# A recommendation tower on one core: four neighbouring quads innermost in the transposed embeddings

### Which function is being tuned?

```python
e = jnp.stack([tbl_0[ids[:, 0]], ..., tbl_25[ids[:, 25]]], axis=1)   # 2048 x 26 x 128, f32
combined = jnp.concatenate([e, r_dense_x[:, None, :]], axis=1)       # 2048 x 27 x 128
interact = jnp.einsum('bfd,bgd->bfg', combined, combined)
z = interact[:, _TRIU_I, _TRIU_J]                                    # 351 pairs of features
h = jnp.concatenate([z, r_dense_x], axis=1)
h = jnp.maximum(h @ W_top1 + b_top1, 0.0)                            # 479 -> 512
h = jnp.maximum(h @ W_top2 + b_top2, 0.0)                            # 512 -> 256
y = h @ W_top3
```

### What does the change do?

`embT` held, for a tile and a quad, the parts, the four rows and 32 feature slots, slot innermost. It now holds blocks of four quads with the quad innermost: the four words of one feature slot lie side by side. Copies of picks and of the dense feature write four words in a row where they wrote single words 32 apart, and turned groups write four slots of four words. The gram matmuls read both operands at a step of four words. The host reorders `ids`, `picked_ids` and a second copy of the dense input to match; the order of the output is as before.

```diff
-        embT = sb("embT", [P, TPI, QUADS, 2, 4, FPAD], F32R)
+        embT = sb("embT", [P, 2, TPI, QB, 4, FPAD, QI], F32R)     # QI = 4, QB = QUADS // QI
...
-                sp.dma_start(feat[:], dense_x[i]).then_inc(s_feat, 16)
+                sp.dma_start(feat[:], dense_quads[i]).then_inc(s_feat, 16)
...
                     mm = pe.matmul(products.rearrange("p (s r g) -> p r s g", s=4, r=2),
-                                   embT[:, t, q, HIGH].rearrange("d s f -> d (s f)"),
-                                   embT[:, t, q, :, :, 0:GSLOTS], start=True, stop=True)
+                                   embT[:, HIGH, t, q // QI, :, :, q % QI].rearrange("d s f -> d (s f)"),
+                                   embT[:, :, t, q // QI, :, 0:GSLOTS, q % QI], start=True, stop=True)
...
-            return embT[:, t, :, part, :, slots[0]:slots[-1] + 1].rearrange("d q s f -> d s q f")
+            return embT[:, part, t, :, :, slots[0]:slots[-1] + 1].rearrange("d b s f q -> d (b s) f q")
...
-            return embT[:, :, :, part, :, NGA].rearrange("d t q s -> d t s q")
+            return embT[:, part, :, :, :, NGA].rearrange("d t b s q -> d (t b s) q")
...
-            return group_ps[...][:, 0:k * P].rearrange("d (f s q) -> d s q f", f=k, s=4)
+            return group_ps[...][:, 0:k * P].rearrange("d (f x q) -> d x f q", f=k, q=QI)
...
-                copy(embT.rearrange("d t q r s f -> d r s (t q) f")[:, :, :, :, NGA + 1 + k],
-                     group_ps[n % 2].rearrange("d (r s x) -> d r s x", r=2, s=4)).then_inc(s_out, 1)
+                copy(embT.rearrange("d r t b s f q -> d (r t b s) f q")[:, :, NGA + 1 + k, :],
+                     group_ps[n % 2].rearrange("d (x q) -> d x q", q=QI)).then_inc(s_out, 1)
```

More of the change, by code:

```diff
@@ L36 @@
 QPS = QUADS // STEPS
+QI = 4
+QB = QUADS // QI
 GSN = TPI * STEPS
@@ L161, with dlrm_tower @@
 ZPAD = (KC - 1) * P
-def dlrm_tower(nc, dense_x, ids, picked_ids, tables, w1_pairs, w1_dense, b1, w2, b2, w3, out):
+def dlrm_tower(nc, dense_x, dense_quads, ids, picked_ids, tables, w1_pairs, w1_dense, b1, w2, b2, w3, out):
     B = ids.shape[0]
@@ L524, in turned_slots @@
             slots = T_GROUPS[g]
-            return embT[:, t, :, part, :, slots[0]:slots[-1] + 1].rearrange("d q s f -> d s q f")
+            return embT[:, part, t, :, :, slots[0]:slots[-1] + 1].rearrange("d b s f q -> d (b s) f q")
         def feat_slot(part):
-            return embT[:, :, :, part, :, NGA].rearrange("d t q s -> d t s q")
-        feat_view = feat.rearrange("d (t s q) -> d t s q", t=TPI, s=4)
+            return embT[:, part, :, :, :, NGA].rearrange("d t b s q -> d (t b s) q")
+        feat_view = feat.rearrange("d (x q) -> d x q", q=QI)
         def turned_group(order, t, g):
             k = len(T_GROUPS[g])
-            return group_ps[group(order, "turn", t, g) % 2][:, 0:k * P].rearrange("d (f s q) -> d s q f", f=k, s=4)
+            return group_ps[group(order, "turn", t, g) % 2][:, 0:k * P].rearrange("d (f x q) -> d x f q", f=k, q=QI)
         @block.scalar
@@ L710, in _ @@
             dve.wait_ge(s_zpad, 1)
-            zeros = z[:, NPAIRS:NPAIRS + FPAD - FEATS]
+            zeros = z[:, NPAIRS:NPAIRS + (FPAD - FEATS) * QI]
             zeros = bass.AP(tensor=zeros.tensor, offset=zeros.offset, ap=[
-                list(zeros.ap[0]), [0, TPI * QUADS * 2 * 4], [1, FPAD - FEATS]])
-            copy(embT.rearrange("d t q r s f -> d (t q r s) f")[:, :, FEATS:FPAD], zeros).then_inc(s_pads, 1)
+                list(zeros.ap[0]), [0, 2 * TPI * QB * 4], [1, (FPAD - FEATS) * QI]])
+            copy(embT.rearrange("d r t b s f q -> d (r t b s) (f q)")[:, :, FEATS * QI:], zeros).then_inc(s_pads, 1)
             for k in range(OH_BUFS):
@@ L794 @@
     w1 = np.asarray(inputs["W_top1"])
+    quads = np.asarray(inputs["ids"]).reshape(-1, TPI, 4, QB, QI, SPARSE).transpose(0, 1, 3, 2, 4, 5)
+    dense = np.asarray(inputs["r_dense_x"]).reshape(-1, NB, D)
     arrays = {
-        "dense_x": np.asarray(inputs["r_dense_x"]).reshape(-1, NB, D).transpose(0, 2, 1),
-        "ids": inputs["ids"],
-        "picked_ids": np.asarray(inputs["ids"]).reshape(-1, TPI, 4, QUADS, SPARSE)[..., PICKED].transpose(
-            0, 4, 2, 1, 3).reshape(-1, NP_, NB),
+        "dense_x": dense.transpose(0, 2, 1),
+        "dense_quads": dense.reshape(-1, TPI, 4, QB, QI, D).transpose(0, 5, 1, 3, 2, 4).reshape(-1, D, NB),
+        "ids": quads.reshape(-1, SPARSE),
+        "picked_ids": quads.reshape(-1, NB, SPARSE)[..., PICKED].transpose(0, 2, 1),
         **{f"tbl_{f}": inputs[f"tbl_{f}"] for f in range(SPARSE)},
@@ L809 @@
     out = nc.dram_tensor("y", (arrays["ids"].shape[0], 1), F32, kind="ExternalOutput").ap()
-    dlrm_tower(nc, ap["dense_x"], ap["ids"], ap["picked_ids"], [ap[f"tbl_{f}"] for f in range(SPARSE)],
+    dlrm_tower(nc, ap["dense_x"], ap["dense_quads"], ap["ids"], ap["picked_ids"], [ap[f"tbl_{f}"] for f in range(SPARSE)],
                ap["w1_pairs"], ap["w1_dense"], ap["b1"], ap["w2"], ap["b2"], ap["w3"], out)
```

### What did one profiled run look like?

How to read it: one execution, slowest core, us unless ns; L and a number is a source line. 1 busy time by engine, 2 the same in 40 slices (tenths; PEclk the granted TensorE clock), 3 DMA queues, 4 the chain that set the end, 5 groups by cost and what they waited for, 6 DMA issues and landing times.

```text
span 422.3 us, 7676 instructions
## 1 busy us (share of the span) xinstructions
PE 349.9 (83%) x2284; PEld 311.4 (74%) x2284; DVE 309.0 (73%) x997; ACT 275.4 (65%) x590; POOL 293.0 (69%) x303
## 2 busy tenths in 40 slices
PE   0567686897989799898989799889989799838786
PEld 0567576896778797897789788888789777736685
DVE  5577577885899569986998579976998589514860
ACT  2545666656886588668876678569865677506852
POOL 6777777777777777777777777777777777773000
PEclk9958955999999989999999899999999899969999
DMA  7963273233224232333223322313223322211000
GB/s 218 254 149 102 62 210 105 54 111 106 64 52 114 55 103 62 70 99 101 62 57 109 103 63 54 109 52 105 62 66 96 106 63 55 52 51 44 0 2 0
DMA packets 19764, 35.94 MB, mean 85 GB/s; under 512 B 8917, under 2 KB 11485, under 8 KB 19748
## 3 DMA queue, kind: packets, MB, share of 16 engines
q0 software_dynamic: 9472, 19.42, 18.9%
q1 hardware_dynamic: 10276, 16.32, 12.9%
HBM read 35.70 MB, written 0.01 MB: 85 GB/s over the span
## 4 chain that ended last, share of the span: by engine, by line
PE 37%; ACT 17%; POOL 15%; issue 11%; DVE 11%; DMA 8%; SPq 2%; POOLq 0%; DVEq 0%; ACTq 0%
POOL emb L356 14%; PE group_ps L399 12%; PE gram_ps L434 8%; PE mlp_ps L457 8%; ACT grams L539 7%; ACT embT L539 6%; PE group_ps L413 5%; DMA w_sb<-tbl 4%; DMA emb<-tbl,idx 4%; DVE grams L735 3%; DVE grams L726 3%; DVE onehot L690 2%; ACT pids L545 2%; PE mlp_ps L466 1%; SPq L294 1%
## 5 line engine op out<-in xcount | busy, mean ns | idle before, releaser
L356 POOL DMA_INDIRECT emb<-tbl,idx x288 | 283.6, 985 | 88.3 <-issue 86.5
L539 ACT ACTIVATE embT<-group_ps 128x512 fp32r<-128x512 f32 (+1 forms) x142 | 106.8, 789 | 92.0 <-PE group_ps L399 58.2
L539 ACT ACTIVATE grams<-gram_ps 32x216 f32<-32x216 f32 x336 | 114.3, 340 | 24.7 <-DVE grams L735 11.5
L690 DVE TENSOR_SCALAR onehot<-pids 125x256 fp32r<-125x256 f32 x480 | 111.1, 302 | 14.0 <-PE group_ps L399 8.5
L434 PE MATMUL gram_ps<-embT 128*128 128x224 f32 x512 | 91.7, 317 | 12.7 <-ACT grams L539 8.0
L399 PE MATMUL group_ps<-onehot,table_hi 125*128 125x256 f32 x480 | 76.2, 305 | 26.2 <-DVE table_lo L697 12.6
L434 PEld LDWEIGHTS gram_ps<-embT 128*128 128x128 f32 x512 | 74.0, 211 | 28.0 <-ACT grams L539 11.5
L399 PEld LDWEIGHTS group_ps<-onehot,table_hi 125*128 125x128 f32 x480 | 66.3, 204 | 30.5 <-issue 16.5
L707 DVE TENSOR_TENSOR embT<-group_ps,embT 128x512 fp32r<-128x512 f32 (+1 forms) x82 | 50.4, 636 | 50.6 <-ACT embT L539 50.0
L726 DVE COPY grams<-gram_ps 32x216 f32<-32x216 f32 x176 | 67.3, 385 | 17.0 <-PE gram_ps L434 12.7
L413 PE MATMUL group_ps<-ident,emb 128*128 128x128 f32 x296 | 49.6, 299 | 25.9 <-DMA emb<-tbl,idx 19.8
(11 more groups left out here) (31 smaller groups left out, 100.6 us busy)
## 6 DMA issues: line engine op xcount, KB each, us to landing
pids<-picked_ids SPq DMA_DIRECT2D x16, 512.0 KB, 4.0
emb<-tbl,idx POOLq DMA_INDIRECT x296, 2.5
grams<-tbl SPq DMA_DIRECT2D x3, 448.0 KB
w_sb<-tbl SPq DMA_DIRECT2D x3, 448.0 KB
feat<-dense_x SPq DMA_DIRECT2D x8, 128.0 KB, 2.7
zT<-dense_x SPq DMA_DIRECT2D x8, 128.0 KB, 2.3
w_sb<-w_pairs SPq DMA_DIRECT2D x1, 512.0 KB
w_sb<-w SPq DMA_DIRECT2D x1, 512.0 KB
```

The lines of the kernel that those rows point to most:

```text
L356: nc.gpsimd.indirect_dma_start(out=emb[t][:, n, :], out_offset=None, in_=tables[f], in_offset=bass.IndirectOffsetOnAxis(ap=idx[t][:, f:f + ...
L539: return nc.scalar.activation(o, x, ACT.Copy)
L690: last = nc.vector.tensor_scalar(onehot[k % OH_BUFS][0:ROWS, c, :], pidf[0:ROWS, k, :], float(c), None, ALU.is_equal)
```

### What were the times without the change?

| | before |
|---|---|
| median of three runs | 425.2 us (424.6 to 426.04) |
| profiled execution, its span | 424.5 us, 422.3 us |
| TensorE busy | 349.9 us, 83% |
| weight loads busy | 311.4 us, 74% |
| VectorE busy | 309.0 us, 73% |
| ScalarE busy | 275.4 us, 65% |
| GpSimd busy | 293.0 us, 69% |
| granted TensorE clock, mean | 0.935 of full speed |

### Faster or slower?

Run time went up by 2.6%.

The kernel became slower: 435.18 us, median of four runs (432.81 to 436.68), against 424.9 us (422.46 to 426.04). The ratio is 1.0255, with a 95% interval of 1.0217 to 1.0293.

The account below looks back on a forecast made before the run. GpSimd's gathers, about 46 us a batch, were taken as the bound. About 32 us saved on ScalarE and some 2 us each on ScalarE and VectorE would end in waits, leaving 0 to 0.5 us: 424.8 us, range 423 to 444 us.

Parts of the forecast that it names:

- the likeliest case's bound: Gathers: GpSimd sets the pace, about 46 us a batch, and TensorE waits for them; 0.50 for within 0.3%.
- The strongest other way: Gram reads at a step take twice as long, 3 us in each of seven batches, some 446 us; slower 0.38.
- the sum: Gram reads: 9 us a batch less about 6 us hidden, 3 us in each of seven batches, some 446 us.
- The copies: ScalarE's copies of picks: 1.13 us becomes 0.60 us, about 32 us saved, almost none on the path to the end.

### Why was the prediction wrong?

The prediction expected no change, 424.8 us, because GpSimd issues the gathers without a pause and everything else would end in waits for them; it gave a slowdown a chance of 0.38. The kernel took 435.18 us.

- **The main cause is the step under the gram reads.** Eight gram matmuls that read both operands at a step of four words take 2.22 us, against 1.13 us in the shortest groups with the words in a row. Most groups before the change took 1.24 to 1.52 us, so in the middle batches the gram matmuls' busy time rose from 11.0 to 17.8 us a batch. With both reads packed again (of other words of the same tile), and all else of the change kept, the kernel took 423.37 us, a ratio of 0.9995 (0.9965 to 1.0024) to the kernel before.
- **The weights decide.** With only the weights at a step the kernel took 433.86 us, with only the moving operand 424.89 us. Eight matmuls took 2.12 us and 1.87 us. The trace shows weight loads and matmuls side by side, and the two costs don't add: 0.99 and 0.74 us alone, 1.09 us together. The Trainium skill, page TensorE: Matmul & The Clock Gate, section Back-to-back issue gap, says that both operations, pipelined, set the spacing of matmuls; these runs agree, as a step in either of the two alone lengthened eight matmuls.
- **The step that failed** was the likeliest case's bound. It held GpSimd to be the bound also behind the change and put the time added to the matmuls at nothing, since no row showed TensorE reading at a step. In fact TensorE had little room: at GpSimd's pace of 46.4 us a batch it was idle for 3.9 us. With 4.4 us more of gram work a batch (the moving operand alone at a step) the kernel took 424.89 us, and TensorE's idle time was down to 0.98 us; with 5.9 us more (the weights alone) it took 433.86 us. The change added 6.8 us, the batch became 48.97 us, and GpSimd began to wait for TensorE's turns, 8.1 us in all.
- **The strongest other way named the right mechanism, with two terms off.** It said that reads at a step take twice as long, 9 us a batch, of which 6 us hide; that is 3 us in each of seven batches and 446 us, above the top of the prediction's own range of 444 us. Twice as long was right (2.22 us against 1.13 us), but it was carried over from ScalarE's writes and no row bore it out, so that it fitted was in part luck. The 9 us were too much, since they started from the shortest groups: 6.8 us were added. Of these 4.2 us hid and the batch grew by 2.6 us, close to the 3 us. What made 446 us too high was above all the end: the sum left out the 8.4 us for which TensorE waited for gathers in the last batch before. The last batch's picks began 17.8 us later (370.16 us instead of 352.33 us), the wait took up 8.4 us of that and other waits 0.5 us, and 9.0 us were left at the second tile. Another 1.2 us were lost behind it.
- **The copies were read rightly.** A pick's copy fell from 1.13 us to 0.60 us, and ScalarE was busy for 25 us less. With packed reads none of it showed in the kernel's time, and TensorE waited 25.5 us for gathers instead of 19.8 us. Once TensorE is the bound it counts: the kernel before with strided reads and its old copies took 444.91 us, 9.7 us above the change and 21.4 us above the kernel before. So the faster copies paid back about half of the damage that the reads did.
- **What is not the cause.** The granted clock was higher after than before (0.961 against 0.935 on average, 1.00 against 0.98 in the middle batches). It even gave some back: behind its wait of 8.4 us for gathers the kernel before ran at 0.60 of full clock from 376.2 to 380.0 us, and four turns and eight MLP matmuls took 1.11 and 2.96 us, against 0.60 and 1.89 us after the change. And GpSimd's gathers took the same time (988 ns against 985 ns).

The rule that a scattered access is slow when each word lies in another 16 bytes explains only part of it. ScalarE's writes fit: 1.13 us word by word, 0.60 us in runs of four. The Trainium skill, page SBUF — State Buffer, section Specifications (TRN2), has lines of 16 bytes and asks for two hits in each for full bandwidth. By that rule reads at a step of two words would be free. They took 1.87 us for eight matmuls against 1.13 us, so here the measurement decides against it for TensorE's reads. The weight loads alone look as the rule has it: 219 ns each at a step of two words against 210 ns packed, and 332 ns at four. So what is left at two words seems to be the moving operand's, though no run had one operand alone at that step. From four words to eight the time of eight matmuls hardly moved (2.22 to 2.27 us), as the rule has it.

### What carries over to other kernels?

A layout that lets an engine write in runs can move the scatter to the reader, so both ends have to be priced; a TensorE operand with no packed inner dimension, the weights above all, should be measured before the layout is built on it. When one engine paces a kernel, work out how many microseconds a batch the next engine has left: here TensorE was idle for 3.9 us, and 4.4 us more of work a batch vanished while 5.9 us more showed. A gain in copies that ends in a wait for gathers is still there, and shows as soon as another engine takes over the pace.

### What did the runs show that was not expected?

- An fp32r gram matmul of 224 columns with 128 columns of weights, in rows of eight: 1.13 us packed, 1.87 us with both operands at a step of two words, 2.22 us at four, 2.27 us at eight. The largest part of the cost is already there at two, where the weight loads are still as short as packed ones (219 ns against 210 ns).
- At a step of four words the weights cost more than the moving operand (2.12 us against 1.87 us for eight), though they have 128 columns against 224.
- TensorE 40 us busier in the same kernel cost only 10 us, because its idle time fell from 72 us to 43 us. Some 20 us of that were idle time ahead of the turns, 16 us of it waits for gathers, and 5 us idle time ahead of the grams.
